# Attention values computed with the values as weights, on small tiles, in a fused decoder layer

**Trace summary.** One profiled execution on the slowest core, in us unless ns is written; L12 is line 12 of the kernel. 1 busy time (PEld: TensorE's weight loads), 2 busy tenths in 40 slices (PEclk: granted clock), 3 DMA queues, 4 the chain that ended last, 5 costly groups with the idle time before them and its releaser, 6 DMA issues.

```text
span 270.3 us, 6196 instructions
## 1 busy us (share of the span) xinstructions
PE 254.9 (94%) x2128; PEld 208.6 (77%) x2129; DVE 195.0 (72%) x495; ACT 148.8 (55%) x296; POOL 117.2 (43%) x217
## 2 busy tenths in 40 slices
PE   8789999999999999989899997999999999999993
PEld 3576979787878798666577776897788888889882
DVE  3797988989898778654567967566996474656566
ACT  2267787878787777566457887448321323222220
POOL 6312413154535352611469895750015626354530
PEclk9999999999999999999999999999999999999998
DMA  5988000000000000000000000000000010010101
GB/s 146 300 290 306 2 4 0 4 0 2 0 2 0 2 0 2 0 0 2 4 1 2 4 2 1 0 2 0 1 2 1 0 41 0 0 39 0 39 0 39
DMA packets 8088, 8.40 MB, mean 31 GB/s; under 512 B 1408, under 2 KB 6784, under 8 KB 7936
## 3 DMA queue, kind: packets, MB, share of 16 engines
q1 hardware_dynamic: 8064, 8.08, 9.5%
HBM read 7.03 MB, written 1.05 MB: 30 GB/s over the span
## 4 chain that ended last, share of the span: by engine, by line
PE 81%; DVE 7%; ACT 6%; issue 3%; POOL 2%; DVEq 0%; ACTq 0%; POOLq 0%
PE ps L1473 19%; PE ps L1480 12%; PE ps L1236 8%; PE ps L1273 5%; PE ps L1260 5%; PE ps L1368 4%; PE ps L1194 3%; PE ps L1253 3%; PE ps L1385 2%; PE ps L1266 2%; ACT s_work L532 2%; PE ps L1347 2%; PE ps L1169 2%; PE ps L1216 2%; PE ps L1334 2%
## 5 line engine op out<-in xcount | busy, mean ns | idle before, releaser
L674 ACT ACTIVATE g_sub<-ps 128x512 f32<-128x512 f32 x40 | 23.9, 598 | 56.9 <-PE ps L1473 56.2
L427 POOL TENSOR_TENSOR g_exp<-g_exp 128x512 f32<-128x512 f32 x24 | 30.9, 1289 | 48.1 <-DVE g_exp L1039 47.0
L494 ACT ACTIVATE xn<-x_res,nb,rs 128x128 f32<-128x128 f32 (+1 forms) x48 | 20.5, 485 | 11.0 <-POOL nb L320 10.8
L956 DVE TENSOR_TENSOR g_sub<-ps,g_sub 128x512 f32<-128x512 f32 x20 | 13.7, 686 | 12.6 <-ACT g_sub L674 12.6
L603 ACT ACTIVATE decay<-ps,giT 128x384 f32<-128x384 f32 x32 | 16.8, 579 | 7.0 <-PE ps L1337 6.9
L326 POOL TENSOR_TENSOR xn_lo<-xnT,xn_hi 128x256 fp32r<-128x256 f32 x8 | 6.0, 752 | 33.9 <-ACT xnT L488 33.9
L1480 PEld LDWEIGHTS ps<-we_d_s,g_sub 128*128 128x128 f32 x160 | 19.5, 191 | 1.2 <-DVE g_sub L956 0.5
L1480 PE MATMUL ps<-we_d_s,g_sub 128*128 128x128 f32 x160 | 20.0, 276 | 0.3 <-DVE g_sub L956 0.3
L759 DVE TENSOR_TENSOR g_sub<-ps,g_max 128x1024 f32<-128x1024 f32 x16 | 19.6, 1224 | 0.5
L538 ACT COPY eT<-ps 128x1024 f32<-128x1024 f32 x16 | 15.5, 1015 | 7.6 <-PE ps L1260 7.5
L758 DVE TENSOR_REDUCE g_max<-ps 128x16 f32<-128x1024 f32 x16 | 19.3, 1206 | 0.0
(11 more groups left out here) (244 smaller groups left out, 680.4 us busy)
## 6 DMA issues: line engine op xcount, KB each, us to landing
ctxT_s<-in_ctxT SPq DMA_DIRECT2D x1, 1024.0 KB, 5.3
x_res<-in_x SPq DMA_DIRECT2D x1, 768.0 KB, 7.5
out<-x_res SPq DMA_DIRECT2D x3, 256.0 KB, 2.3
we_g_s<-in_we_g SPq DMA_DIRECT2D x1, 640.0 KB, 4.9
we_u_s<-in_we_u SPq DMA_DIRECT2D x1, 640.0 KB, 6.1
we_d_s<-in_we_d SPq DMA_DIRECT2D x1, 640.0 KB, 7.5
wg<-in_wgT SPq DMA_DIRECT2D x1, 512.0 KB, 3.9
qblk_s<-in_qblk SPq DMA_DIRECT2D x1, 512.0 KB, 5.4
```

The lines of the kernel that those rows point to most:

```text
L427: pool.tensor_tensor(acc[:], acc[:] if e > 1 else yw[0][:], yw[e % 2][:], ALU.add).then_inc(acc_p, 1)
L494: ins = act.activation(xn[:, n, :], x[:, t * TT + n, :], ACT.Identity, bias=nb[:, n:n + 1], scale=rs[:, n:n + 1])
L674: act.activation(si[par][:], halves(ps0, par), ACT.Silu).then_inc(si_a, 1)
```

**Old kernel.**

| what | us |
|---|---|
| median of 3 runs | 274.39 (273.02 to 275.62) |
| profiled execution, its own time | 272.48 |
| its span in the trace | 270.3 |
| TensorE busy | 254.9 (94%) |
| VectorE busy | 195.0 (72%) |
| ScalarE busy | 148.8 (55%) |
| GpSimd busy | 117.2 (43%) |
| one settled attention step | 12.45 |

**Computes.**

```python
scores = jnp.einsum('zhld,bhncd->bhnlc', q, kc) * scale
scores = jnp.where(causal[None, None, None], scores, -jnp.inf)
probs = jax.nn.softmax(scores, axis=-1)
attn = jnp.einsum('bhnlc,bhncd->bhld', probs, vc)
weighted = jnp.einsum('bhld,bthl->bthd', attn, gates)
out = weighted.reshape(B, T, C) @ W_p.T
```

**Patch.** The values become the weights: 64 rows (the visible tokens of one chunk) by 32 columns (two heads' 16 channels, a column of ones, padding), and the transposed probabilities of 64 rows and 128 columns move. The result has channels on the partitions (32 for each of four pairs of heads), one bank of ps1 for each chunk; ScalarE copies it to a new tile avT, and four TensorE transposes put it with latents on the partitions into ps4, the projection's bank, where VectorE reads it. The next step's scores wait for that copy instead of VectorE. The order of steps is changed on every engine: the gate transposes of the second token tile move into the next step, those of the first ahead of the values; VectorE's statistics, moments and residual, GpSimd's sum of the keys and ScalarE's copies and exponentials change places, and VectorE's loop over the steps is written out. Declarations of semaphores and constants are left out here.

```diff
@@ -148,12 +144,12 @@
         xn_hi, xn_lo = sb("xn_hi", [C, T], F32R), sb("xn_lo", [C, T], F32R)
         wg_hi, wg_lo = sb("wg_hi", [C, H * L], F32R), sb("wg_lo", [C, H * L], F32R)
         k12, kT = sb("k12", [C, 2, P]), sb("kT", [C, P])
-        vaug = sb("vaug", [P, VCOLS])
+        vaug, avT = sb("vaug", [P, HP, 32]), sb("avT", [P, TT, 256])
         s_max, s_work = sb("s_max", [P, 16]), sb("s_work", [P, 3, 1024])
         s_sub, prob, pT = (s_work[:, i, :] for i in range(3))
         g_max, g_sub, g_exp = sb("g_max", [P, TT, H]), sb("g_sub", [P, TT, 1024]), sb("g_exp", [P, TT, 1024])
         eT = sb("eT", [P, HP, T])
-        a_rden, a_n = sb("a_rden", [P, HP, TT]), sb("a_n", [P, HP, TT, D])
+        a_rden, a_n = sb("a_rden", [P, TT, HP]), sb("a_n", [P, TT, HP, D])
         lat = sb("lat", [P, HP, 32])
         wu, wnT = sb("wu", [P, 2, T]), sb("wnT", [C, T])
         w_rden, wn = sb("w_rden", [P, NH * HP]), sb("wn", [P, TT, C])
...
@@ -252,6 +248,7 @@
         ROUND = 4
         group_of = lambda b: int(b >= B - 2)
         score_bank = lambda h: (ps1, ps2)[h // 2][:, 512 * (h % 2):512 * (h % 2) + 512]
+        value_cols = lambda n: ps1[:, 512 * n:512 * n + 256]
         halves = lambda ps, j: ps[:, 512 * (j % 2):512 * (j % 2) + 512]
...
@@ -299,9 +296,7 @@
             own.step(pool.memset(vaug[:], 0.0))
             for h2 in range(2):
                 own.step(pool.memset(lat[64 * h2:64 * h2 + 64, :, 2 * D + h2:2 * D + h2 + 1], 1.0))
-            va = vaug[:, 0:HP * TT * WV].rearrange("q (p n j) -> q p n j", p=HP, n=TT)
-            for n in range(TT):
-                own.step(pool.memset(va[64 * n:64 * n + 64, :, n, 2 * D:WV], 1.0))
+            own.step(pool.memset(vaug[:, :, 2 * D:2 * D + 1], 1.0))
             own.step(pool.memset(zeros[:], 0.0))
             own.step(pool.memset(sums[:, P:2 * P], -1.0))
             own.step(pool.memset(ones_f[:], 1.0))
...
@@ -335,15 +330,15 @@
                 pool.wait_ge(ah_v, t + 1)
                 if not (isinstance(t, int) and t == 0):
                     pool.wait_ge(wt_mm, t)
-                pool.tensor_tensor(lat[0:64, :, 0:D], a_n[0:64, :, 0, :], a_n[0:64, :, 1, :], ALU.add).then_inc(lat_p, 1)
+                pool.tensor_tensor(lat[0:64, :, 0:D], a_n[0:64, 0, :, :], a_n[0:64, 1, :, :], ALU.add).then_inc(lat_p, 1)
 
             def attn_step(t, front=True, nxt=True, tail=True):
                 if front:
                     low_part(t + 1)
+                    turn_keys(t + 1)
                 if nxt:
                     scale_bias(var1_v, t + 2, mv1, ve1[:], rs1[:], nb1[:], xn1_a, rs1_p)
                 if front:
-                    turn_keys(t + 1)
                     latents(t)
                 if tail:
                     scale_bias(var2_v, t - 1, mv2, ve2[:], rs2[:], nb2[:], xn2_a, rs2_p)
...
@@ -505,11 +500,9 @@
             def copy_v(t, tail):
                 act.wait_ge(k_v, t + 1)
                 if tail:
-                    act.wait_ge(at_mm, t)
+                    act.wait_ge(av_mm, t)
                 vps = ps3[:, 2 * P:3 * P].rearrange("q (p j) -> q p j", p=HP)
-                va = vaug[:, 0:HP * TT * WV].rearrange("q (p n j) -> q p n j", p=HP, n=TT)
-                act.copy(va[0:64, :, 0, 0:2 * D], vps[0:64])
-                act.copy(va[64:128, :, 1, 0:2 * D], vps[64:128]).then_inc(v_a, 1)
+                act.copy(vaug[:, :, 0:2 * D], vps).then_inc(v_a, 1)
 
             def exp_scores(t, tail):
                 act.wait_ge(ssub_v, t + 1)
...
@@ -528,8 +521,14 @@
             def copy_pT(t, tail):
                 act.wait_ge(pt_mm, t + 1)
                 if tail:
+                    act.wait_ge(av_mm, t)
+                act.copy(pT[:], ps1[:]).then_inc(pT_a, 1)
+
+            def copy_avT(t, tail):
+                act.wait_ge(av_mm, t + 1)
+                if tail:
                     act.wait_ge(at_mm, t)
-                act.copy(pT[:], ps1[:]).then_inc(pT_a, 1)
+                act.copy(avT[:], ps1[:].rearrange("p (n c) -> p n c", n=TT)[:, :, 0:256]).then_inc(avT_a, 1)
 
             def copy_eT(t, n, ps, tail):
                 act.wait_ge(et_mm, 2 * t + n + 1)
...
@@ -539,14 +538,20 @@
 
             def step(t, tail=True, q=True, rows=False):
                 copy_v(t, tail)
+                if tail:
+                    copy_eT(t - 1, 0, ps0, q)
+                normalise(t + 1, rs1, nb1, xn1, rs1_p, xn1_a)
+                if tail:
+                    copy_eT(t - 1, 1, ps2, q)
                 if q:
                     normalise(t - 2, rs2, nb2, xn2, rs2_p, xn2_a)
-                normalise(t + 1, rs1, nb1, xn1, rs1_p, xn1_a)
+                exp_scores(t, tail)
                 if tail:
                     copy_wu(t)
                 if q:
                     copy_qT(t - 2)
-                exp_scores(t, tail)
+                if tail:
+                    exp_gates(t, 0, False)
                 act.wait_ge(g_mm, 2 * t + 2)
                 if rows:
                     act.wait_ge(gr_mm, 1)
...
@@ -556,27 +561,30 @@
                 copy_pT(t, tail)
                 if tail:
                     copy_wnT(t)
-                exp_gates(t, 0, not tail)
+                else:
+                    exp_gates(t, 0, True)
+                copy_avT(t, tail)
                 exp_gates(t, 1, not tail)
-                copy_eT(t, 0, ps0, tail)
-                copy_eT(t, 1, ps2, tail)
 
             def last_step(t):
                 copy_v(t, True)
+                copy_eT(t - 1, 0, ps0, True)
+                copy_eT(t - 1, 1, ps2, True)
                 normalise(t - 2, rs2, nb2, xn2, rs2_p, xn2_a)
                 copy_round()
                 copy_gates(ROUND)
+                exp_scores(t, True)
                 copy_wu(t)
-                exp_scores(t, True)
                 copy_qT(t - 2)
                 exp_gates(t, 0, False)
+                copy_gates(t - 2)
                 copy_pT(t, True)
-                copy_gates(t - 2)
                 copy_wnT(t)
                 log_parts(0)
+                copy_avT(t, True)
                 exp_gates(t, 1, False)
+                copy_eT(t, 0, ps0, True)
                 copy_rows(0)
-                copy_eT(t, 0, ps0, True)
                 copy_eT(t, 1, ps2, True)
 
             step(0, tail=False, q=False)
...
@@ -781,54 +789,48 @@
                    ALU.add).then_inc(x1_v, 1)
                 dve.wait_ge(x1_v, t)
 
-            def step(t, nxt=2, tail=True):
+            def step(t, nxt=2, tail=True, q=True):
 
                 first = not tail
-                if nxt == 2 and not first:
-                    stats(t + 2, bn1)
                 subtract_max(ps1, 16, s_max[:], s_sub[:], s_mm, t + 1, None if first else p_a, t, ssub_v)
-                if nxt == 2 and not first:
-                    moments(bn1, mv1, var1_v)
                 subtract_max(ps0, H, g_max[:, 0, :], g_sub[:, 0, :], g_mm, 2 * t + 1, None if first else ge_a, 2 * t - 1, gsub_v)
                 if first:
                     dve.wait_ge(x_ld, 16)
+                if nxt == 2:
                     stats(t + 2, bn1)
                 if tail:
                     weights(t)
                 subtract_max(ps2, H, g_max[:, 1, :], g_sub[:, 1, :], g_mm, 2 * t + 2,
                              None if first else ge_a, 2 * t, gsub_v)
-                if first:
-                    dve.wait_ge(rs1_p, 2)
-                    moments(bn1, mv1, var1_v)
                 if nxt:
                     keys(t + 1)
+                if tail:
+                    attn_residual(t)
+                if nxt == 2:
+                    dve.wait_ge(rs1_p, t + 2)
+                    moments(bn1, mv1, var1_v)
+                if tail:
+                    stats(t - 1, bn2)
                 dve.wait_ge(at_mm, t + 1)
-                av = ps1[:].rearrange("q (p w) -> q p w", p=HP)
-                den = av[:, :, 0:TT * WV].rearrange("q p (n j) -> q p n j", n=TT)[:, :, :, 2 * D]
-                own.step(dve.reciprocal(a_rden[:], den))
+                av = ps4[:].rearrange("q (n p j) -> q n p j", n=TT, p=HP)
+                own.step(dve.reciprocal(a_rden[:], av[:, :, :, 2 * D]))
                 if tail:
                     dve.wait_ge(lat_p, t)
-                if nxt == 2:
-                    dve.wait_ge(rs1_p, t + 3)
 
                 def normalise_half(h2):
                     r = slice(64 * h2, 64 * h2 + 64)
-                    chunks = av[r, :, 0:TT * WV].rearrange("q p (n j) -> q p n j", n=TT)
-                    return tt(a_n[r], chunks[:, :, :, D * h2:D * h2 + D], a_rden[r].unsqueeze(3).to_broadcast([64, HP, TT, D]), ALU.mult)
+                    return tt(a_n[r], av[r, :, :, D * h2:D * h2 + D], a_rden[r].unsqueeze(3).to_broadcast([64, TT, HP, D]), ALU.mult)
 
                 normalise_half(0).then_inc(ah_v, 1)
-                if tail:
-                    attn_residual(t)
                 normalise_half(1).then_inc(at_v, 1)
                 if tail:
-                    stats(t - 1, bn2)
```

(100 more changed lines are left out.)

**After the run.** Run time went down by 1.2%.

The changed kernel takes 271.25 us in the median of 20 runs (269.43 to 274.17) beside 273.99 us (272.21 to 275.98) of the kernel before: a ratio of 0.9883, 95% interval 0.9854 to 0.9913, so 1.2% faster. The profiled execution took 270.26 us with a span of 268.5 us (before: 272.48 and 270.3).

What follows compares the result with a forecast made beforehand. The prediction took TensorE's instruction stream as the bound, VectorE close behind. It summed -2.4 us for six steps, about -1.0 at the start and -1.0 at the end to -4.4, forecasting 270.0 us, between 266.5 and 274.0.

Steps and rivals of the forecast that it cites:

- The bound: Settled attention step of 12.45 us: TensorE's instruction stream, busy 12.24 us, sets the time, with VectorE close behind at 11.10.
- the doubt that not all of TensorE's saving would reach the end: Settled step: VectorE, 11.10 of about 11.8 us busy, has hardly any slack, so -0.4 is counted of TensorE's -0.64 us.
- The value matmuls, estimated 1.0 us: Each attention step: eight value matmuls of 1.97 us on TensorE give way to sixteen on small tiles, estimated at 1.0 us.
- The value transposes, 0.44 us: Each attention step: four added TensorE transposes cost 0.44 us, taken from eight in 0.89 us.
- The wait behind the projection, 0.1 us: Each attention step: the new ScalarE copy hides mostly behind the projection, leaving TensorE about 0.1 us.
- Steps 1 to 6, -2.4 us: Six attention steps: each becomes 0.4 us shorter, together -2.4 us.
- The sum for TensorE: Each attention step: 1.0 + 0.44 + 0.1 - 1.97 - 0.21 = -0.64 us, the 0.21 being the covered wait for the probabilities' copy.
- The start, -1.0 us: Start of the attention: the keys no longer stand behind GpSimd's power of 0.70 us, about -1.0 us.
- The end, -1.0 us: End of the attention: one gate copy of 1.03 us and its transposes come earlier, about -1.0 us.

**Why the prediction was right, and what made the kernel faster.**

The kernel became 1.2% faster for two reasons of about equal size, less a loss. First, the small value tiles: the value matmuls fell from 1.97 to 0.60 us in each step, of which a settled step of 12.45 us kept 0.30; with the tiles in the old order it kept 0.22, and steps 1 to 6 together gained 1.53 of 1.68 us. Second, the start: step 0 fell from 11.45 to 9.90 us, and with GpSimd's sum of the keys put back behind the norm's power in that step alone it was 11.46 again. Against them stands the last attention step, 1.16 us longer. The total, 271.25 us, was forecast as 270.0 with a range of 266.5 to 274.0. That it came out so near is in part luck: a gain of 4.4 us was added up, the two traces show 2.07 and the medians 2.74, and of the three stretches that were added up one came out larger, one smaller and one with the other sign.

- **The bound.** The prediction held that TensorE's stream sets the settled step, with VectorE close behind. That is so: in the changed kernel the chain of a step is TensorE's but for 0.60 us. With the projection moved to another bank that wait vanished, and the step fell by 0.23 us to 11.92, not by 0.61: the gate transposes then waited for ScalarE's exponential, which had waited for VectorE. So the doubt that not all of TensorE's saving would reach the end was sound.
- **The value matmuls, estimated 1.0 us.** They took 0.60. The estimate scaled the sixteen 128-row, 32-column matmuls of the mixing (1.44 us) by their columns and took nothing off for twice as many tiles. The trace shows what that is worth: the records of the value matmuls begin in groups of eight, 0.11 to 0.13 us apart, those of the mixing with as many moving columns in groups of four, 0.11 us apart, and those of the value matmuls before one at a time, 0.11 us apart. With one row half put first and the other after it in the program they took 0.62 us, and still eight records began in some 0.11 us, so that four at a time was not tried. The Trainium skill, page "TensorEngine Tiling (Array Packing)", section "Performance Considerations", advises for a moving side of up to 64 columns to swap weights and moving data and to tile the columns; with 34 moving columns before, the 1.97 and 0.60 us of the traces agree.
- **The value transposes, 0.44 us.** They stand in the chain with 0.63, which is behind a wait; the projection grew from 0.53 to 0.66 and the gate transposes from 1.75 to 1.89, while the gate matmuls, which no longer stand right behind the scores, fell by 0.21. The groups that grew follow tiled matmuls (the 64-row, 32-column values, the 64-row scores). The same page of the Trainium skill, section "Tiling Modes", says that a change of tiling mode drains TensorE; these rows agree with it, but no run isolated it.
- **The wait behind the projection, 0.1 us.** This step failed. The prediction looked only at the new ScalarE copy and took the projection to hide it, which it does: avT is done 0.05 us after the projection. It overlooked that the transposes write the bank in which VectorE still has to read the projection: 0.60 us in each step. That is 0.5 too little, beside 0.4 too much for the values.
- **Steps 1 to 6, -2.4 us.** Measured -1.68. The sum for TensorE was -0.64 a step, of which 0.24 were taken off for VectorE's new order; that was meant for something else than the bank, and too small.
- **The start, -1.0 us.** The prediction had the keys no longer stand behind GpSimd's power of 0.70 us. It named the right cause and only one of two paths, and its size was low: measured -1.55. In the kernel before the keys were done at 21.97 us, but the second step's scores started at 22.42, behind VectorE's reading of the values, which had waited for the result of that power and ended at 22.28. The change took that wait away too, as the scores now wait for ScalarE's copy avT; so by this trace the earlier keys alone would have brought little, though no run tried them without the tiles. There is another condition that the prediction did not see: with the pushed gate transposes left in step 0, TensorE waited for their exponential until 21.2 us, and step 0 was 11.15 us although the keys were early.
- **The end, -1.0 us.** Wrong in sign: the last step is 1.16 us longer. The prediction counted the first half of the gate transposes, which leaves the end, and forgot that the half pushed on from step 6 arrives there. The last step holds three halves, 1.02, 0.87 and 1.04 us, against 1.76 for the two of before; TensorE also stands there 0.6 us for the residual, as in each step, and the copy behind the last half still precedes the heads. With the tiles in the old order, where nothing is pushed, the last step was 0.46 us longer than before, so the other 0.70 came with the new order, the third half among it.

**What to carry to other kernels.**

When a small result is moved into another PSUM bank to free one, look at who still has to read that bank: here TensorE stood 0.60 us a step for VectorE's residual. Such a wait is not yet what its removal is worth: with the projection in a bank of its own the step was 0.23 us shorter, since the next wait lay close behind. Work that is pushed from one step into the next is not gone; it piles up in the last step. Where several chains hold the first step, putting one back can lose nearly all of the gain (here 1.56 us for the keys and 1.25 for the gate transposes, of 1.55), so one of them tried alone says little.

**What the runs showed of the hardware that was not expected.**

Sixteen float32 matmuls of 64 rows, 32 weight columns and 128 moving columns take 0.60 us in a row, 37 ns each on average. They leave 32 records, which begin in four groups of eight: 7 ns from record to record in a group, and 0.11 to 0.13 us from group to group. The same 0.11 us lie between groups of four where the tiles are 32 columns by 128 rows and 128 columns move (the mixing), between pairs where they are 64 rows by 128 columns (the scores), and between single records of full matmuls. So by these starts as many records go on together as there are tiles. The Trainium skill, page "TensorEngine Tiling (Array Packing)", section "Tiling Modes", lists eight tiles of 64 x 32 that work independently, which agrees with the groups of eight. With the matmuls of one row half ahead of those of the other it was 0.62 us and groups of four, twice as often. Why that order too keeps eight under way is open.
